# A decoder block on one core: the softmax maxima's bf16 parts move from VectorE to GpSimd, the output gets a staging buffer of its own, and all five instruction orders are replaced

## The chip, the core and the metric

The kernel runs on one core of a Trainium2 chip. A core has a matrix engine (TensorE, PE in the rows; PEld is its weight load), a vector engine (VectorE, DVE), an activation engine (ScalarE, ACT), a general engine (GpSimd, POOL) and a queue engine that issues the DMAs (SyncE, SP). Each engine works through its own list of instructions in order, and semaphores hold an instruction back until what it needs is there. The metric is the time of one execution on the device in microseconds; lower is better.

## What is computed

One post-norm decoder layer over 8 sequences of 128 tokens and 256 channels, all in float32 outside the feed-forward weights:

```
x = layernorm(x + lightning_attention(x))        # 16 heads, per-head decay, rmsnorm and gate, output projection
x = layernorm(x + cross_attention(x, ctx, mask)) # 16 heads of width 8, softmax over 256 keys
x = layernorm(x + ffn(x))                        # ternary weights, silu(gate) * up, rms_norm, projection
# cross attention, channel-first: q = Wq x + bq, k = Wk ctx + bk, v = Wv ctx + bv
#   scores[t, s] = q[:, t] . k[:, s] * 8**-0.5 ; softmax over s ; out = v softmax
```

The softmax needs, for each head, batch and query, the maximum over the 256 keys.

## The kernel before, in words

The work is cut into four pairs of sequences (n) and eight batches (b = 2n, 2n + 1). Each engine has a function for every stage, and a table `ORDER` holds, for each engine, the written-out list of stages with their indices; `schedule()` reads it and the engine's code calls the functions in that order. Nothing else sets the order of the work. The three figures behind HEADSUM, WO, GATE and the like are the pair and the span of batches.

The stages that matter here:

- `W_CAST`, `W_SUM`, `W_HAT`, `W_ROUND`, `W_PUT` c: the feed-forward weights come in 12 chunks of 128x512. ACT casts a chunk, PE sums its groups, ACT copies the scale out (L984), DVE makes the ternary values (L1163 to L1169), POOL rounds them (L1434, L1435), ACT puts them in place (L992).
- `Q_PROJ` to `GATE_PROJ`, `SC`, `HEADSUM`, `SPREAD`, `WO`, `NORM1` n: the first attention. ACT and DVE first sort wq and wk by head (`SORT_Q`, L913, L1115).
- `XK`, `XV`, `QX` n: projections of the cross attention. Queries and keys are split by POOL (`split`, L1364 to L1422) in three bf16 parts, written to DRAM and gathered by SP (`STACK_K`, `STACK_Q`) in stacks `q_st`, `k_st`, so that one bf16 matmul of 54 rows gives a float32-like product.
- `DOTS b g`, g = 0 to 7: PE computes the scores of two heads in the order query by key (L758), DVE reduces them to their maxima (L1270) into `row_max`. PE has one pair of banks for them, so it waits for the reduction before the next.
- `MAXT b half`: DVE splits the negated maxima of a half in three bf16 parts, in four dependent operations on 128x16 (128x32 for batch 0, which has one part only); L1281 to L1284, 15 times in all. PE turns the parts (L770), ACT copies them to `max_t` (L1014), SP writes them by three DMAs in rows of `q_st` (L550).
- `EXP b g`: PE computes the scores again in the order key by query, now with the maxima's rows in the product (L783, waits for the three DMAs), ACT takes the exponentials of two heads at once (L1007), PE multiplies them with the values (`AV`, L803). Again PE waits for ACT before the next.
- `DEN`, `MIX`, `STATS2`, `NORM2` b: division by the sums, with POOL's `widen` (L1364, `rden_wide`), residual sum (L1510, L1512) and normalization.
- `X2T`, `UP n f`, `HID`, `DOWN n j`, `SSQ`, `FIN`, `STORE` n: the feed-forward block of a pair. PE turns x2 (L848), `UP` computes gate and up halves (L870), ACT takes tanh (L1067), DVE multiplies, ACT and POOL split the hidden values in two parts (L1077, L1530), `DOWN` multiplies them (L892), `FIN` on DVE (L1340) forms the sum and its statistics, ACT normalizes (`STORE`, L1044) and SP stores (L555).
- `KEEP`, `KEEP_END`: matmuls on zeros that keep PE at work (L581, L587).

Before the change, the output `y3` lies in the buffer `hid[0]`, which is also the first hidden tile of the next pair. So the tanh of `UP n 0` on ACT waits until the store of the pair before has been written:

```
y3 = hid[0][:, :].rearrange("p (b e) -> p b e", b=2)
...
                if n and f == 0:
                    act.wait_ge(out_wr, 16 * n)
```

The functions that the change touches, with the line numbers of the profile:

## Time and profile before

| what | value |
|---|---|
| median of 3 runs | 314.41 us |
| lowest and highest | 310.21 and 317.16 us |
| the profiled execution's own time | 314.87 us |
| its span, first to last instruction | 313.1 us |
| instructions in the profile | 6913 |
| mean granted TensorE clock | 0.946 of full speed |

The rows further down are from that one profiled execution; their times count from the first instruction of the span. A bracket behind a row of a timeline is the idle time of the engine just before it and what ended it. The granted clock is 1.00 at 2.4 GHz and 0.50 at 1.2 GHz.

### The profile page before, as it was taken

The numbers are of one execution on the slowest core, as the hardware profiler recorded it, in microseconds if no ns is written. First come the engines' busy times: TensorE is split into PE (matmuls) and PEld (weight loads), VectorE is DVE, ScalarE is ACT, GpSimd is POOL, SyncE is SP. The second block draws the span as 40 slices with busy tenths as digits, with TensorE's granted clock in tenths as the row PEclk, the third lists the DMA queues.
The fourth block names the chain that finished last, engine by engine and source line by source line (L and its number), as shares of the span: only waits on it lengthen the run. The fifth ranks groups of instructions, "written<-read, shape, count | busy, mean of one in ns | idle before, by whom it ended". The sixth has DMA issues, their size and how long they took to land.

```text
span 313.1 us, 6913 instructions
## 1 busy us (share of the span) xinstructions
PE 270.1 (86%) x2458; PEld 179.4 (57%) x2470; DVE 224.5 (72%) x381; ACT 164.5 (53%) x270; POOL 165.3 (53%) x293
## 2 busy tenths in 40 slices
PE   6989787989498899888989998989998799995980
PEld 3766564646254455655557665547764467583970
DVE  4667589598997878796877868788877876224562
ACT  6624403444543665572456655575666668843531
POOL 4865647884862187330647576444644501675242
PEclk9999999799667799999999999999999999997895
DMA  5542234704350031123123223123212110000001
GB/s 166 160 150 59 68 88 105 209 0 122 131 153 3 4 96 43 29 60 83 31 67 106 64 62 95 35 78 78 59 37 55 33 37 3 1 2 0 33 2 35
DMA packets 24604, 20.69 MB, mean 66 GB/s; under 512 B 5506, under 2 KB 19962, under 8 KB 24570
## 3 DMA queue, kind: packets, MB, share of 16 engines
q1 hardware_dynamic: 24570, 20.24, 23.7%
q8 instruction: 20, 0.33, 0.4%
q14 instruction: 14, 0.11, 0.1%
...
## 4 chain that ended last, share of the span: by engine, by line
PE 53%; DVE 10%; issue 6%; ACT 5%; POOL 4%; SPq 2%; DMA 1%; ACTq 0%; POOLq 0%; DVEq 0%
PE work_ps L870 8%; PE av_ps L803 7%; PE sum_ps L892 5%; PE dots_ps L758 5%; PE logit_ps L783 4%; ACT e_all L1007 3%; DVE row_max L1270 2%; PE work_ps L829 2%; PE work_ps L661 2%; PE work_ps L832 2%; PE sum_ps L601 2%; SPq L412 2%; PE logit_ps L581 1%; PE work_ps L743 1%; PE dots_ps L870 1%
## 5 line engine op out<-in xcount | busy, mean ns | idle before, releaser
L1270 DVE TENSOR_REDUCE row_max<-dots_ps 128x4 f32<-128x1024 f32 x64 | 78.1, 1220 | 14.6 <-PE dots_ps L758 13.7
L1007 ACT ACTIVATE e_all<-logit_ps 128x1024 f32<-128x1024 f32 x64 | 65.3, 1020 | 34.7 <-PE logit_ps L783 19.3
L1530 POOL TENSOR_TENSOR hl<-hid,hh 128x512 fp32r<-128x512 f32 x14 | 17.9, 1280 | 33.1 <-ACT hh L1077 30.0
L803 PE MATMUL av_ps<-e_all,v_pad 128*32 128x256 f32 x512 | 34.2, 385 | 0.0
L758 PE MATMUL dots_ps<-k_st,q_st 54*128 54x256 bf16 x256 | 25.8, 280 | 5.7 <-DVE row_max L1270 5.5
L870 PE MATMUL work_ps<-x2h,wgu_s 128*128 128x256 f32 x112 | 30.0, 304 | 0.5 <-DVE xq_s L1251 0.2
L783 PE MATMUL logit_ps<-q_st,k_st 57*128 57x256 bf16 x256 | 25.4, 277 | 4.2 <-ACT e_all L1007 3.2
L870 PE MATMUL work_ps<-x2l,wgu_s 128*128 128x256 f32 x112 | 28.2, 288 | 0.0
L870 PEld LDWEIGHTS work_ps<-x2h,wgu_s 128*128 128x128 f32 x112 | 22.1, 198 | 5.5 <-issue 3.9
L870 PEld LDWEIGHTS work_ps<-x2l,wgu_s 128*128 128x128 f32 x112 | 22.2, 198 | 0.0
L661 PE MATMUL work_ps<-q_s,k_m 32*128 32x128 f32 x224 | 18.4, 308 | 4.3 <-ACT k_m L951 1.8
L758 PEld LDWEIGHTS dots_ps<-k_st,q_st 54*128 54x128 bf16 x256 | 7.8, 95 | 24.6 <-DVE row_max L1270 11.3
L661 PEld LDWEIGHTS work_ps<-q_s,k_m 32*128 32x128 f32 x224 | 15.5, 208 | 8.8 <-issue 5.0
L803 PEld LDWEIGHTS av_ps<-e_all,v_pad 128*32 128x32 f32 x512 | 13.4, 109 | 11.9 <-issue 6.1
L1180 DVE TENSOR_TENSOR sT<-work_ps,decay 128x1024 f32<-128x1024 f32 x14 | 17.1, 1221 | 3.8 <-PE work_ps L661 3.0
L581 PE MATMUL logit_ps<-still 128*128 128x512 bf16 x52 | 17.3, 440 | 2.6 <-POOL still L1367 1.1
L783 PEld LDWEIGHTS logit_ps<-q_st,k_st 57*128 57x128 bf16 x256 | 9.5, 96 | 13.9 <-ACT e_all L1007 5.5
L892 PE MATMUL sum_ps<-wp_s,hh 128*128 128x256 f32 x64 | 17.4, 306 | 0.0
L1316 DVE SCALAR_TENSOR_TENSOR hid<-hid,work_ps 128x512 f32<-128x512 f32 x13 | 8.9, 686 | 10.0 <-ACT hid L1067 9.8
L892 PE MATMUL sum_ps<-wp_s,hl 128*128 128x256 f32 x64 | 15.7, 279 | 0.0
L1364 POOL TENSOR_SCALAR rden_wide<-rden 128x256 f32<-128x256 f32 x8 | 3.2, 405 | 21.3 <-DVE rden L1290 19.2
L1067 ACT ACTIVATE hid<-work_ps 128x512 f32<-128x512 f32 x13 | 7.8, 597 | 12.7 <-PE work_ps L870 8.2
...
## 6 DMA issues: line engine op xcount, KB each, us to landing
...
```

Of the source, the lines that this page charges most:

```text
L581: mm(logit_ps[1][:, :], still[:, 0:P], still[:, :], start=True, stop=True)
L661: last = mm(score_bank(n, u)[1][:, k * P:(k + 1) * P], k1_m[i][rows, at], q1_s[rows, at], start=True, stop=True)
L758: last = mm(dots_ps[r][:, tc * D:(tc + 1) * D], q_st[b % 2][rows, SLOT_OF[g], tc * P:(tc + 1) * P], k_st[b % 2][rows, SLOT_OF[g], :], star ...
L783: last = mm(logit_ps[r][:, half * D:(half + 1) * D], k_st[c % 2][rows, SLOT_OF[g], half * P:(half + 1) * P], q_st[c % 2][rows, SLOT_OF[g], ...
L803: last = mm(av_ps[32 * j:32 * j + 32, o * D:(o + 1) * D], v_pad[c % 3][:, half, 8 * r + SLOT_OF[2 * q + m], :], e_s[(4 * q + 2 * m + r) % ...
L870: last = mm(ps[:, k * NB:(k + 1) * NB], wgu_s[:, c, row:row + P], part[:, c, :], start=at == 0, stop=at == len(steps) - 1)
L892: last = mm(sum_ps[:, beta * D:(beta + 1) * D], part[j % 2][:, k, beta * N:(beta + 1) * N], wp_s[:, 2 * j + k, :], start=j == 0 and beta = ...
L1007: fn(e_all[:, at:at + 1024], logit_pair[:, :], ACT.Exp, scale=DOT_SCALE).then_inc(exp_made, 2)
L1180: v.tensor_tensor(sT_all[:, (u % 4) * 512:(u % 4 + 2) * 512], score_banks(n, u), decay[:, u % 4:u % 4 + 2, :].rearrange("p g c -> p (g c)" ...
L1270: v.tensor_reduce(maxima, dots_pair[:, :].rearrange("p (r a s) -> p r a s", r=2, a=2), AX.X, ALU.max).then_inc(max_made, 2)
L1316: v.scalar_tensor_tensor(out=h, in0=h, scalar=1.0, in1=ps[:, :], op0=ALU.add, op1=ALU.mult).then_inc(h_gated, 1)
L1530: g.tensor_tensor(flat(hl[j % 2]), hid_of(n, j), flat(hh[j % 2]).bitcast(F32), ALU.subtract).then_inc(h_split, 1)
```

## The change

Three things change in the code. First, `maxT` moves from DVE's program to POOL's. It now takes five operations instead of four: negated cast, remainder, cast, remainder, cast; the first two parts are the same numbers with the sign handled on the way, and the wait for `max_made` and for PE's former transposition goes with it. Second, `y3` gets a buffer of its own; the tanh of `UP n 0` no longer waits for `out_wr`, and `FIN n` on DVE does. Third, all five lists in `ORDER` are replaced; the stages in them are the same, but for MAXT's engine. Of the lists, the lines that the text below speaks of:

```diff
@@ -75,88 +75,88 @@
...
     "sync": """
-        LOAD_LD, LOAD_WQ, LOAD_T 0, LOAD_WK, LOAD_M, LOAD_W, LOAD_LATE, LOAD_X 0, LOAD_C 0, LOAD_WO, LOAD_MASK 0, MASK_OUT, LOAD_RAW, LOAD_T 1,
...
+        LOAD_WQ, LOAD_LD, LOAD_T 0, LOAD_WK, LOAD_W, LOAD_LATE, LOAD_C 0, LOAD_M, LOAD_MASK 0, LOAD_X 0, LOAD_WO, LOAD_RAW, W_CAST 0, LOAD_T 1,
...
     "tensor": """
...
-        DOTS 0 0, W_SUM 3, KEEP 26, KEEP 27, HEADSUM 1 0 2, KEEP 28, DOTS 0 1, Q_PROJ 2, W_SUM 4, K_PROJ 2, G_PROJ 2, GATE_PROJ 2, SPREAD 1 0 2,
...
-        KEEP 56, KEEP 57, W_SUM 10, MAXT 0 0, SC 2 3, KEEP 58, DOTS 1 1, EXP 0 0, QX 1 0 2, DOTS 1 2, EXP 0 1, SC 2 4, EXP 0 2, EXP 0 3, DOTS 1 3,
...
-        UP 2 5, MAXT 7 1, EXP 7 2, UP 2 6, EXP 7 3, UP 2 7, EXP 7 4, EXP 7 5, DEN 6, EXP 7 6, EXP 7 7, DOWN 2 1, MIX 6, AV_LAST 7, DOWN 2 2, DEN 7,
-        KEEP_END 0, DOWN 2 3, KEEP_END 1, MIX 7, KEEP_END 2, KEEP_END 3, SSQ 2, KEEP_END 4, X2T 3, KEEP_END 5, KEEP_END 6, KEEP_END 7, UP 3 0, UP 3 1,
...
+        KEEP 25, DOTS 0 0, KEEP 26, KEEP 27, HEADSUM 1 0 2, DOTS 0 1, Q_PROJ 2, W_SUM 4, K_PROJ 2, G_PROJ 2, GATE_PROJ 2, DOTS 0 2, SPREAD 1 0 2,
...
+        KEEP 57, W_SUM 9, KEEP 58, DOTS 1 1, W_SUM 10, MAXT 0 0, SC 2 3, DOTS 1 2, EXP 0 0, QX 1 0 2, EXP 0 1, SC 2 4, W_SUM 11, DOTS 1 3, EXP 0 2,
...
+        KEEP_END 0, DOWN 2 2, MIX 7, SSQ 2, DOWN 2 3, KEEP_END 1, KEEP_END 2, KEEP_END 3, KEEP_END 4, KEEP_END 5, X2T 3, KEEP_END 6, KEEP_END 7,
+        KEEP_END 8, UP 3 0, UP 3 1, UP 3 2, UP 3 3, UP 3 4, UP 3 5, UP 3 6, DOWN 3 0, UP 3 7, DOWN 3 1, KEEP_END 9, KEEP_END 10, KEEP_END 11,
...
     "scalar": """
-        DECAY 0, SORT_Q, DECAY 1, SORT_K, Q_PROJ 0, DECAY 2, DECAY 3, G_PROJ 0, K_PROJ 0, V_PROJ 0, GATE_PROJ 0, K_SILU 0, W_CAST 0, GATE 0 0 1,
...
-        X2T 3, STORE 2, UP 3 0, UP 3 2, HID 3 1, UP 3 4, HID 3 3, UP 3 6, HID 3 5, HID 3 7, STORE 3
+        SORT_Q, DECAY 0, DECAY 1, SORT_K, Q_PROJ 0, G_PROJ 0, DECAY 2, K_PROJ 0, DECAY 3, GATE_PROJ 0, V_PROJ 0, K_SILU 0, W_CAST 0, W_CAST 1,
...
+        UP 3 0, STORE 2, UP 3 2, HID 3 1, UP 3 4, HID 3 3, UP 3 6, HID 3 5, HID 3 7, STORE 3
...
     "vector": """
...
-        WO 0 0 1, Q_SILU 1, HEADSUM 0 1 2, NORM1 0 0 1, SC 1 0, QX_BIAS 0 0 1, V_SILU 1, SPREAD 0 1 2, SC 1 1, WO 0 1 2, SC 1 2, W_HAT 1, NORM1 0 1 2,
-        SC 1 3, QX_BIAS 0 1 2, W_HAT 2, GATE 1 0 2, DOTS 0 0, HEADSUM 1 0 2, W_HAT 3, W_HAT 4, K_SILU 2, Q_SILU 2, DOTS 0 1, SPREAD 1 0 2, DOTS 0 2,
...
+        SPREAD 0 0 1, WO 0 0 1, HEADSUM 0 1 2, W_HAT 1, SC 1 0, NORM1 0 0 1, V_SILU 1, QX_BIAS 0 0 1, SPREAD 0 1 2, SC 1 1, WO 0 1 2, SC 1 2,
+        NORM1 0 1 2, SC 1 3, QX_BIAS 0 1 2, W_HAT 2, GATE 1 0 2, DOTS 0 0, HEADSUM 1 0 2, W_HAT 3, DOTS 0 1, W_HAT 4, K_SILU 2, Q_SILU 2, DOTS 0 2,
...
     "gpsimd": """
...
+        XK_BIAS 1, W_ROUND 7, W_ROUND 8, MAXT 0 0, W_ROUND 9, W_ROUND 10, QX_BIAS 1 0 2, MAXT 1 0, HEADSUM 2 0 2, V_PAD 1 0, MAXT 1 1, XK_BIAS 2,
+        DEN 0, MAXT 2 0, V_PAD 1 1, W_ROUND 11, MAXT 2 1, MIX 0, V_PAD 2 0, DEN 1, STATS2 0, MIX 1, STATS2 1, WO 2 0 2, MAXT 3 0, QX_BIAS 2 0 2,
+        HID 0 1, HEADSUM 3 0 2, HID 0 3, SQ_ADD 0 1, MAXT 3 1, HID 0 5, SQ_ADD 0 2, XK_BIAS 3, DEN 2, MAXT 4 0, SQ_ADD 0 3, HID 0 7, MIX 2, MAXT 4 1,
+        SSQ 0, STATS2 2, V_PAD 2 1, DEN 3, FIN 0, MIX 3, STATS2 3, WO 3 0 2, MAXT 5 0, QX_BIAS 3 0 2, HID 1 1, MAXT 5 1, HID 1 3, SQ_ADD 1 1,
+        V_PAD 3 0, V_PAD 3 1, SQ_ADD 1 2, HID 1 5, HID 1 7, SQ_ADD 1 3, DEN 4, MAXT 6 0, MIX 4, SSQ 1, MAXT 6 1, STATS2 4, FIN 1, DEN 5, MIX 5,
+        STATS2 5, MAXT 7 0, HID 2 1, MAXT 7 1, HID 2 3, SQ_ADD 2 1, HID 2 5, DEN 6, SQ_ADD 2 2, HID 2 7, MIX 6, SQ_ADD 2 3, DEN 7, STATS2 6, MIX 7,
...
@@ -303,7 +303,7 @@
         def hid_of(n, j):
             return hid_last[j - 2] if n == PAIRS - 1 and j >= 2 else hid[j % 2][:, :]
 
-        y3 = hid[0][:, :].rearrange("p (b e) -> p b e", b=2)
+        y3 = sb("y3_s", [P, 2, D])[:, :, :]
...
@@ -1060,8 +1060,6 @@
 
                     act.wait_ge(h_split, 4 * n + j - 1)
                     act.wait_ge(hsq_made, 4 * n + j - 1)
-                if n and f == 0:
-                    act.wait_ge(out_wr, 16 * n)
                 if n == 0 and f == 0:
                     act.wait_ge(w_made, W_CHUNKS)
...
-            def maxT(b, half):
-
-                first, units = turned_units(b, half)
-                w = 2 * units
-                dve.wait_ge(max_made, XH * b + first + units)
-                if b or half:
-                    dve.wait_ge(maxT_mm, turned(b, half) - 1)
-                maxima, left = row_max[b % 2][:, 2 * first:2 * first + w], max_r[:, 0:w]
-                part = [max_p[:, k * w:(k + 1) * w] for k in range(3)]
-                after(v.tensor_scalar(part[0], maxima, -1.0, None, ALU.mult))
-                after(v.scalar_tensor_tensor(out=left, in0=maxima, scalar=-1.0, in1=part[0], op0=ALU.mult, op1=ALU.subtract))
-                after(v.tensor_copy(part[1], left))
-                v.tensor_tensor(part[2], left, part[1], ALU.subtract).then_inc(max_split, 1)
...
             def fin(n):
                 dve.wait_ge(down_mm, 4 * (n + 1))
                 dve.wait_ge(inv3_made, n + 1)
+                if n:
+                    dve.wait_ge(out_wr, 16 * n)
                 for beta in range(2):
                     v.scalar_tensor_tensor(out=y3[:, beta, :], in0=sum_ps[:, beta * D:(beta + 1) * D], scalar=inv3[:, beta:beta + 1],
                                            in1=x2_s[n % 2][:, beta, :], op0=ALU.mult, op1=ALU.add).then_inc(down_used, 1)
...
+            def maxT(b, half):
+                first, units = turned_units(b, half)
+                w = 2 * units
+                pool.wait_ge(max_made, XH * b + first + units)
+                if b or half:
+                    pool.wait_ge(maxT_mm, turned(b, half) - 1)
+                maxima, left = row_max[b % 2][:, 2 * first:2 * first + w], max_r[:, 0:w]
+                part = [max_p[:, k * w:(k + 1) * w] for k in range(3)]
+                after(g.tensor_scalar(part[0], maxima, -1.0, 0.0, ALU.mult, ALU.add))
+                after(g.tensor_tensor(left, maxima, part[0], ALU.add))
+                after(g.tensor_scalar(part[1], left, -1.0, 0.0, ALU.mult, ALU.add))
+                after(g.tensor_tensor(left, left, part[1], ALU.add))
+                g.tensor_scalar(part[2], left, -1.0, 0.0, ALU.mult, ALU.add).then_inc(max_split, 1)
```

## Rows read from the trace of the kernel before

**Rows 1.** The page: busy time of each engine, share of the span, instructions.
```profile
PE 270.1 (86%) x2458; PEld 179.4 (57%) x2470; DVE 224.5 (72%) x381; ACT 164.5 (53%) x270; POOL 165.3 (53%) x293
```

**Rows 2.** Windows: stretch, length, busy PE, PEld, DVE, ACT, POOL; clock, DMA share, GB/s.
```profile
0.00:50.00 50.00, 42.42 (x358) 29.66 (x362) 33.21 (x65) 19.99 (x45) 31.13 (x81) 1.00 0.40 114
50.00:101.00 51.00, 41.51 (x286) 24.91 (x285) 44.11 (x66) 23.69 (x44) 35.39 (x50) 0.84 0.38 105
101.00:270.00 169.00, 155.10 (x1599) 99.59 (x1601) 130.33 (x216) 103.81 (x153) 79.07 (x133) 0.99 0.20 54
270.00:313.10 43.10, 31.03 (x228) 25.28 (x226) 16.80 (x35) 16.98 (x29) 19.75 (x30) 0.84 0.04 13
```

**Rows 3.** Waits of PE, 101 to 270 us: total us, times, longest.
```profile
PE dots_ps L758 <- DVE row_max L1270: 4.7, 7, 1.3
PE logit_ps L783 <- ACT e_all L1007: 3.0, 8, 1.1
...
PE work_ps L840 <- POOL rden_wide L1364: 1.0, 2, 0.6
```

**Rows 4.** Windows at the low clock (columns as in rows 2).
```profile
98.60:105.00 6.40, 6.40 (x47) 2.76 (x49) 4.94 (x7) 1.02 (x1) 2.01 (x2) 0.50 0.02 4
...
286.00:292.40 6.40, 6.06 (x24) 4.85 (x25) 1.40 (x5) 2.39 (x5) 1.29 (x4) 0.50 0.12 41
```

**Rows 5.** Windows, max_p's instructions alone, 101 to 270 us: PE, PEld, DVE; clock, DMA, GB/s.
```profile
101.00:270.00 169.00, 3.27 (x14) 1.38 (x14) 15.08 (x56) 0.99 0.20 54
```

**Rows 6.** Timeline: start, length, engine, line; last half's chain, PE's turn of its parts.
```profile
261.33 0.17 DVE L1284 TENSOR_TENSOR max_p<-max_r,max_p 128x16 bf16<-128x16 f32 x1
...
263.99 0.24 PE L770 MATMUL work_ps<-ident_b,max_p 128*48 128x128 bf16 x1
```

**Rows 7.** Timeline around 210.5 us: POOL and DVE beside each other.
```profile
210.44 1.17 POOL L1420 TENSOR_TENSOR xq_s<-xq_s,xq_parts 128x512 f32<-128x512 f32 x1
...
210.62 1.02 DVE L1284 TENSOR_TENSOR max_p<-max_r,max_p 128x16 bf16<-128x16 f32 x1
```

**Rows 8.** Timeline of PE: the first transposition of maxima.
```profile
97.14 0.23 PE L770 MATMUL work_ps<-ident_b,max_p 128*96 128x128 bf16 x1 [1.14 <-ACT sq_sum L984]
```

**Rows 9.** Timeline of PE at 248 us: a wait for DVE.
```profile
248.44 0.39 PE L758 MATMUL dots_ps<-k_st,q_st 54*128 54x256 bf16 x4 [1.29 <-DVE row_max L1270]
```

**Rows 10.** Groups by form: count | busy us, mean ns | idle before, releaser.
```profile
L1444 POOL TENSOR_TENSOR rgt<-rgt,ms 128x16 f32<-128x16 f32 x6 | 1.5, 249 | 0.5
...
L1270 DVE TENSOR_REDUCE row_max<-dots_ps 128x4 f32<-128x1024 f32 x64 | 78.1, 1220 | 14.6 <-PE dots_ps L758 13.7 <-issue 0.5
```

**Rows 11.** Timeline of POOL: a step of 16 columns beside DVE's rounding.
```profile
26.97 0.66 POOL L1443 TENSOR_TENSOR rgt<-rg 128x16 f32<-128x16 f32 x1
```

**Rows 12.** Groups by form on POOL (columns as in rows 10).
```profile
L1530 POOL TENSOR_TENSOR hl<-hid,hh 128x512 fp32r<-128x512 f32 x14 | 17.9, 1280 | 33.1 <-ACT hh L1077 30.0 <-issue 3.1
...
L1364 POOL TENSOR_SCALAR rden_wide<-rden 128x256 f32<-128x256 f32 x8 | 3.2, 405 | 21.3 <-DVE rden L1290 19.2 <-issue 2.1
```

**Rows 13.** Timeline of PE: the first projection.
```profile
6.06 3.63 PE L601 MATMUL sum_ps<-xT_s,wq_t 128*128 128x256 f32 x8 [1.31 <-ACT wq_t L913]
```

**Rows 14.** Timeline of DVE: the idle stretch ahead of chunk 4.
```profile
61.83 0.29 DVE L1163 TENSOR_SCALAR sq_sum<-sq_sum 128x512 bf16<-128x512 bf16 x1 [2.64 <-ACT sq_sum L984]
```

**Rows 15.** Timeline of PE: the transposition ahead of the last up-projections.
```profile
286.16 1.12 PE L848 MATMUL work_ps<-ident,x_s 128*128 128x128 f32 x4 [2.84 <-ACT x_s L1039]
```

**Rows 16.** Chain that ended last: start, length, what (16 matmuls of UP 3 each).
```profile
288.73 3.76 PE work_ps L870 x16
292.49 2.01 PE dots_ps L870 x16
```

**Rows 17.** Timeline of ACT, SP and DVE: stores and what waits for them.
```profile
291.42 0.60 ACT L1067 ACTIVATE hid<-work_ps 128x512 f32<-128x512 f32 x1 [2.29 <-DMA out<-hid]
...
202.32 0.41 SPq L555 DMA_DIRECT2D out<-hid  x1
...
240.00 0.86 DVE L1340 SCALAR_TENSOR_TENSOR hid<-sum_ps,inv,x_s 128x256 f32<-128x256 f32 x2
```

More of the change, by code:

```diff
@@ new lines @@
+        SSQ 0, DOTS 5 0, AV_LAST 3, DOWN 0 3, MAXT 4 1, EXP 4 0, DEN 3, DOTS 5 1, XV 3, MIX 3, DOTS 5 2, EXP 4 1, WO 3 0 2, EXP 4 2, EXP 4 3,
+        DOTS 5 3, X2T 1, EXP 4 4, DOTS 5 4, QX 3 0 2, DOTS 5 5, EXP 4 5, UP 1 0, UP 1 1, EXP 4 6, MAXT 5 0, EXP 4 7, DOTS 5 6, UP 1 2, UP 1 3,
+        DOTS 5 7, AV_LAST 4, UP 1 4, DOWN 1 0, EXP 5 0, UP 1 5, DOTS 6 0, UP 1 6, EXP 5 1, DOTS 6 1, DOWN 1 1, UP 1 7, DOTS 6 2, EXP 5 2, MAXT 5 1,
+        DOTS 6 3, DEN 4, DOTS 6 4, EXP 5 3, DOWN 1 2, DOTS 6 5, EXP 5 4, MIX 4, DOTS 6 6, DOWN 1 3, EXP 5 5, MAXT 6 0, DOTS 6 7, SSQ 1, EXP 5 6,
```

120 lines of the change are left out of this document (55 added, 65 removed).

## Prediction, made before the changed kernel ran

> **What bounds the kernel now.** I read the page first: the busy time of each engine [rows 1]. TensorE (PE) is busy 86% of the span, VectorE (DVE) 72%, GpSimd (POOL) 53%. That average hides stages, so I cut the span by windows [rows 2]. Up to 50 us the projections and the first attention pair run in short dependent steps. From 50 to 101 us the feed-forward weights are rounded while the maxima of batch 0 are found; DVE is busy 44.1 of 51 us, and much of PE's work is filler, so DVE is the bound. From 101 to 270 us PE is busy 155.1 of 169 us and DVE 130.3: PE is the bound, and all that a better order can win there is 13.9 us. After that only the last pair's serial tail is left, with PE idle for 12 of 43 us.
>
> What ends PE's idle time between 101 and 270 us stands in the waits [rows 3]: 4.7 us on the row maxima of DVE, 3.0 us on the exponentials of ACT, 1.0 us on POOL's widened reciprocals, and shorter ones. The last view is the granted clock [rows 4]: it is at 0.50 (1.2 GHz) from 98.6 to 105 and from 286 to 292.4 us, while its mean from 101 to 270 is 0.99 (2.4 GHz nearly throughout).
>
> **The maxima leave DVE.** A half's chain is four operations in a row, 15 times. From 101 to 270 us they keep DVE busy for 15.1 us in 56 operations [rows 5], 0.27 us each, although an undisturbed one takes 0.17 [rows 6]. The cause shows at 210.62: the last operation of a chain took 1.02 us and ended just after the POOL subtraction beside it [rows 7]. The Trainium skill (SBUF — State Buffer, section "SBUF: two separate sides") says that DVE and GpSimd hold a shared port pair exclusively for a whole instruction, and the other one waits; by that rule some 5.5 us of the 15.1 are waiting (15.1 less 56 times 0.17), and what moves to POOL can make DVE's two-input operations wait in return. The trace agrees in that row.
>
> What is DVE's time worth? Up to 101 us one wide chain falls, and PE's transposition after it, at 97.14, waited for ACT's sq_sum copy, not for the chain [rows 8]: nothing. Between 101 and 270 us PE waited 4.7 us for DVE's maxima. The largest piece, 1.29 us at 248.44 [rows 9], lies ahead of that half's own chain, so I leave it out: **3.4 us**. Bounds: 0 (another engine ends the same idle time) and 7 (half of PE's 13.9).
>
> **The maxima arrive on POOL.** Five operations, with a hand-over after each. The nearest rows are POOL's Newton steps of 16 columns, 0.25 us with 0.08 between two [rows 10]: 5 × 0.25 + 4 × 0.08 = 1.6 us a half, against 0.17 × 4 and three gaps on DVE. The dear end is a step that ran beside a DVE rounding operation, 0.66 us [rows 11]: 5 × 0.66 + 0.3 = 3.6 us. I take 1.6, as DVE's main load from 101 us on is the reduction out of PSUM, 64 times 1.22 us [rows 10], which reads no second input from SBUF. POOL then stands at 165 + 15 × 1.3 = 185 us, 59%: no bound by its sum.
>
> Is the later result late? In the last half DVE ended the chain at 261.50 and PE turned the parts only at 263.99 [rows 6]: 2.5 us of slack, against 0.9 us more on POOL, or 2.9 at the dear end. What waits behind a chain in POOL's list are the splits for the stacks, the reciprocals' widening, the residual sums and the low halves of the hidden values. POOL idled 21.3 us ahead of its eight widenings and 33.1 us ahead of 14 such subtractions [rows 12], 2.7 and 2.4 us each, both more than 1.6. Cost: nothing; the dear end is rival C.
>
> **The order.** Three moves can be followed in rows.
> (1) SP issues wq ahead of the log decay, and ACT sorts wq ahead of its first exponentials. PE waited 1.31 us for that sorting at 6.06 us [rows 13]; the load moves forward by one DMA issue, and one pair of exponentials leaves its front: **0.5 us**, bounds 0 and 1.3.
> (2) DVE idled 2.64 us ahead of 61.83, waiting for weight chunk 4's scale [rows 14]. The reduction of DOTS 0 1 (1.22 us, rows 10), which came after that chunk, now stands ahead of it, in this hole, in a stage that DVE bounds: **1.2 us**. Bounds -2 and 3: W_HAT 1 now stands ahead of SC 1 0 and of the first normalization and can hold both back by a chunk's 2 us; or it fills holes as well.
> (3) The tail. PE did SSQ 2 and three fillers between MIX 7 and X2T 3, then idled 2.84 us in front of X2T [rows 15]. Now DOWN 2 3 and two more fillers stand there too (DOWN 2 2 has taken DOWN 2 3's place ahead of MIX 7). Eight more matmuls (half of the 16 that take 2.01 us, rows 16) and two fillers are about 1.4 us, so the idle piece shrinks to some 1.4 us, near the size of the one at 248.44 [rows 9], where the clock stayed up. If it stays up here, the first 16 matmuls of UP 3 take 2.01 instead of 3.76 us [rows 16]: **1.8 us**, bounds 0 (it falls all the same) and 2.3 (X2T and fillers too).
> All other moves I count at nothing, plus or minus 3 us: no row tells for or against them.
>
> **The output's own buffer.** The tanh of a pair's first up-projection no longer waits for the store before it. That wait ended one idle stretch only, 2.29 us ahead of 291.42 [rows 17], while PE went on through its next matmuls from 288.73 to past 294.5 without a pause [rows 16]: nothing, upper bound 0.9. In return FIN on DVE waits for the former pair's store, with all of DVE's list behind it. Store 0 was issued at 202.32 and FIN 1 began at 240.00 [rows 17]: long landed, nothing.
>
> **Sum.** 0.5 + 1.2 + 3.4 + 1.8 = 6.9 us. The profiled execution took 314.87 us, 1.8 more than its span: 314.87 - 6.9 = **308.0 us**. It lies 0.46 us above the median of 314.41, far inside the runs' 310.21 to 317.16, so the sum stays as it is. It is 2.0% under the median, just about what a measurement of this kernel can tell from no change.
>
> **Rivals.** (A) PE stays the bound, and DVE's time comes back off the path. For it: PE's idle time is cut into pieces of 0.2 to 1.3 us, and ACT, POOL and the DMA end more of them together than DVE does [rows 3]. Against it: DVE leads that list. Then 0.5 + 1.2 + 1.8 are left at best: 311.4 to 313, say 312 us.
> (B) The clock. If the new order also spares the fall at 98.6, PE's 6.4 busy us there could shrink by 3.2; DVE's 4.94 us are next [rows 4], so 1.5 us at once and as much again from what follows, faster logits and exponentials: 308.0 - 3.0 = 305 us. For it: one more maximum of batch 1 now stands ahead of the transposition. Against it: the fall followed an idle stretch of PE that ended with an ACT copy [rows 8], which is still there.
> (C) Slower: POOL comes last. Place: its list from 101 to 270 us, where a chain that waits for a maximum holds back all behind it. Price: at the dear 3.6 us, less the 2.7 us of idle time, 0.9 us at each of eight widenings, for which PE's MIX waited 1.0 us even before [rows 3], and 3.6 less 2.4 at some six of the subtractions: 7.2 + 7.2 = 14.4 us, against 3.5 us won elsewhere: 325.8 us. It decides from the point where a chain passes 2.7 us. The Trainium skill (GPSIMD Engine Reference, section 4.1 Engine selection) speaks for C: elementwise work belongs on VectorE, with GpSimd at about twice the time for two inputs. The rows here show 0.25 against 0.17 us at 16 columns, nearer to 1.5 times.
> That the change doesn't do what it says is no rival: by the diff the four operations leave DVE's list for good.
>
> **Chances.** Forecast (305.5 to 310.5 us) 0.45, A 0.30, B 0.15, C 0.10. The likeliest is the forecast, so 308.0. The limit of 2% is 308.1 us: B and 0.30 of the forecast fall below it, with 0.02 of A, 0.47; most of A, the forecast's upper third and the near end of C lie within, 0.42; C's rest and a stray fall of the clock, 0.11. The range leaves out C and the far end of B, and takes in A with the unknown moves: 302 to 315.5.
>
> **What would show it.** Right: DVE near 209 us busy and POOL near 185; POOL chains of 1.4 to 1.9 us; PE's waits for DVE's maxima from 101 to 270 us near 1.3 us; logits of batch 0 at 98 to 100.5 us; the clock at 1.00 under UP 3. Wrong: PE waiting over 3 us for POOL, chains over 2.7 us, or a new stretch at 0.50 between 105 and 270 us. If the time from the first logits to the last is unchanged, A holds.

## The result and the profile after

The changed kernel takes 309.38 us in the median of 21 runs, against 314.82 us of the kernel before in 21 runs beside them, a ratio of 0.983. The prediction was 308.0 us, in a range from 302 to 315.5. The ratios from here on compare each kernel's fast runs alone (of the changed kernel 7 of the 21, 303.06 to 307.33 us): for the change 0.9715, with an interval of 0.967 to 0.976. The runs of the changed kernel spread widely with TensorE's mean granted clock: from 303.06 us at 0.965 to 318.30 us at 0.915. The profiled execution took 316.78 us, at 0.915, and is to be read with that in mind.

The page of the changed kernel: busy time and share of the span of each engine, then the granted clock in 40 slices (9 is full speed, 5 is half).

```profile
PE 276.5 (88%) x2459; PEld 182.8 (58%) x2470; DVE 210.2 (67%) x321; ACT 165.6 (53%) x270; POOL 181.6 (58%) x368
...
PEclk9965996599995779999999999999999999999796
```

DVE lost 14.3 us and POOL gained 16.3 us [rows 1], near the 209 and 185 us forecast. The clock falls in the third and fourth slice, in the seventh and eighth and from the thirteenth to the fifteenth. The windows by stage, with the granted clock behind the engines: 0.86 and 0.80 in the first two stages, against 1.00 and 0.84 before [rows 2].

```profile
0.00:50.00 50.00, 42.51 (x292) 29.66 (x297) 31.63 (x60) 21.88 (x48) 29.63 (x74) 0.86 0.39 114
50.00:101.00 51.00, 43.69 (x307) 26.87 (x312) 39.98 (x61) 19.56 (x36) 35.15 (x56) 0.80 0.32 92
101.00:270.00 169.00, 157.09 (x1604) 99.65 (x1602) 121.30 (x165) 103.89 (x155) 94.54 (x207) 0.97 0.21 58
```

What PE waited for from 101 to 270 us (total, times, longest), against [rows 3]:

```profile
PE dots_ps L758 <- DVE row_max L1268: 2.5, 5, 1.2
PE logit_ps L783 <- ACT e_all L1007: 1.9, 3, 1.3
```

The wait for the row maxima fell from 4.7 to 2.5 us, less than to the forecast 1.3; there is none for POOL's parts. The five operations of a chain on POOL, grouped by line (ns min/median/max, first and last start):

```profile
L1490 POOL TENSOR_SCALAR max_p<-row_max x15: 204/206/218, 99.9 to 264.5; 128x16 bf16<-128x16 f32 x14, 128x32 bf16<-128x32 f32 x1
...
L1493 POOL TENSOR_TENSOR max_r<-max_r,max_p x15: 217/218/245, 100.8 to 265.4; 128x16 f32<-128x16 f32 x14, 128x32 f32<-128x32 f32 x1
L1494 POOL TENSOR_SCALAR max_p<-max_r x15: 204/205/218, 101.1 to 265.7; 128x16 bf16<-128x16 f32 x14, 128x32 bf16<-128x32 f32 x1
```

Not one of the 15 was stretched. The last row of a chain starts 1.2 us after the first and takes 0.2 us: 1.4 us a chain, against 1.6 forecast. In the tail PE still idles in front of X2T 3, but shortly:

```profile
289.69 0.66 PE L848 MATMUL work_ps<-ident,x_s 128*128 128x128 f32 x4 [0.95 <-ACT x_s L1039]
...
291.81 0.42 PE L870 MATMUL work_ps<-x2h,wgu_s 128*128 128x256 f32 x1 [0.81 <-ACT x2h L1050]
```

X2T 3 takes 0.66 us instead of 1.12, after 0.95 us of idle time instead of 2.84 [rows 15]. But the clock was at 0.50 from 292.0 to 295.4 us, and the first 16 matmuls of UP 3 take 3.62 us, nearly as long as before (3.76, rows 16). The first tanh waits for them, where it waited for the store before [rows 17]. The row of the chain that ended last, and ACT's timeline:

```profile
291.81 3.62 PE work_ps L870 x16
```

```profile
293.75 0.60 ACT L1065 ACTIVATE hid<-work_ps 128x512 f32<-128x512 f32 x1 [2.77 <-PE work_ps L870]
```

I read each profile of this study in three stretches: up to the start of the first exponential (ACT's first `e_all` operation), from there to the end of the last one, and from there to the end of the span. The 64 exponentials before and after (the last one takes 1.03 us):

```profile
L1007 ACT ACTIVATE e_all<-logit_ps x64: 1002/1023/1032, 102.1 to 274.3; 128x1024 f32<-128x1024 f32 x64
```

```profile
L1007 ACT ACTIVATE e_all<-logit_ps x64: 1002/1024/1027, 109.2 to 278.0; 128x1024 f32<-128x1024 f32 x64
```

| kernel | to the first exponential | first to last | last to the end |
|---|---|---|---|
| before | 102.1 us | 173.2 us | 37.8 us |
| changed | 109.2 us | 169.8 us | 36.0 us |

So the second stretch is 3.4 us and the third 1.8 us shorter, exactly the terms of the sum for them, and the first is 7.1 us longer, where 1.7 us less was forecast. Whether the reasons are as right as these two sizes is what the experiments ask.

### The profile page after: what moved, and what is told of

It reads as the page before. It is cut to its first block, busy times and chain, and to the rows that moved or that the text cites. A ratio compares the mean times of both kernels' runs of the same rounds, so it can differ in the third digit from the quotient of the medians.

```text
span 315.0 us, 6925 instructions
## 1 busy us (share of the span) xinstructions
PE 276.5 (88%) x2459; PEld 182.8 (58%) x2470; DVE 210.2 (67%) x321; ACT 165.6 (53%) x270; POOL 181.6 (58%) x368
## 4 chain that ended last, share of the span: by engine, by line
PE 50%; DVE 7%; issue 6%; POOL 5%; ACT 4%; SPq 2%; DMA 2%; ACTq 0%; POOLq 0%; DVEq 0%
PE av_ps L803 8%; PE work_ps L870 7%; PE dots_ps L758 6%; PE logit_ps L783 5%; PE sum_ps L892 3%; DVE row_max L1268 3%; PE work_ps L661 3%; PE logit_ps L581 2%; PE work_ps L829 2%; PE work_ps L832 2%; ACT e_all L1007 2%; PE work_ps L743 1%; PE work_ps L840 1%; PE work_ps L715 1%; PE sum_ps L626 1%
## 5 line engine op out<-in xcount | busy, mean ns | idle before, releaser
L803 PE MATMUL av_ps<-e_all,v_pad 128*32 128x256 f32 x512 | 34.4, 386 | 0.0
L661 PE MATMUL work_ps<-q_s,k_m 32*128 32x128 f32 x224 | 19.9, 326 | 3.3 <-DVE xk_s L1235 1.2
L661 PEld LDWEIGHTS work_ps<-q_s,k_m 32*128 32x128 f32 x224 | 17.0, 225 | 8.6 <-issue 3.3
L581 PE MATMUL logit_ps<-still 128*128 128x512 bf16 x52 | 18.4, 458 | 4.0 <-issue 1.2
L1300 DVE SCALAR_TENSOR_TENSOR hid<-hid,work_ps 128x512 f32<-128x512 f32 x13 | 8.9, 686 | 14.0 <-ACT hid L1065 13.9
L678 PE MATMUL sum_ps<-sT,v_pad 128*32 128x128 f32 x224 | 12.5, 359 | 3.8 <-DVE v_pad L1149 2.6
```

The costliest lines, as they stand in the source:

```text
L581: mm(logit_ps[1][:, :], still[:, 0:P], still[:, :], start=True, stop=True)
L661: last = mm(score_bank(n, u)[1][:, k * P:(k + 1) * P], k1_m[i][rows, at], q1_s[rows, at], start=True, stop=True)
L678: last = mm(sum_bank(n, beta)[32 * k:32 * k + 32, col:col + N], v1_pad[:, beta, h, :], sT[u % 4][:, k * P:(k + 1) * P], start=h % 2 == 0, ...
L803: last = mm(av_ps[32 * j:32 * j + 32, o * D:(o + 1) * D], v_pad[c % 3][:, half, 8 * r + SLOT_OF[2 * q + m], :], e_s[(4 * q + 2 * m + r) % ...
```

## The experiments

### The maxima put back on VectorE, in the new order

The function of before is back in VectorE's program, and its 15 stages in that list; in the diffs of the lists one stage stands on a line.

```diff
-                pool.wait_ge(max_made, XH * b + first + units)
+                dve.wait_ge(max_made, XH * b + first + units)
...
     "vector": """
...
         DOTS 3 3,
+        MAXT 3 0,
         GATE 3 0 2,
...
         DOTS 4 0,
+        MAXT 3 1,
         DOTS 4 1,
...
     "gpsimd": """
...
         WO 2 0 2,
-        MAXT 3 0,
         QX_BIAS 2 0 2,
...
```

> The changed kernel with one part undone: the maxima's parts are made on VectorE again by the four operations of before, each half's chain behind the reduction that it stood behind before; buffer and all other lists as in the changed kernel. Theory 1 (the move is worth the 3.4 us of the sum): the ratio to the kernel before goes from 0.9715 to about 0.982, the first-to-last logits grow by 3 to 4 us and TensorE's waits for the row maxima by 2 to 3 us. Theory 2 (the order alone won, VectorE's time lies off the path): the ratio stays within 0.005 of 0.9715 and the first-to-last logits within 1 us. Theory 3 (the new lists are only good with the move): above 0.99.

Measured: 0.996 (0.992 to 1.000). Of the change's 2.85% nearly all is gone, 7.7 us. The second stretch takes 173.8 us again, which is 4.0 of them; the rest must lie outside it, most likely ahead of it: the profiles with the new head start their first exponential anywhere from 97.4 to 109.2 us (104.8 here), with the falls of the clock. But the waits from 101 to 270 us are not those that the prediction spoke of:

```profile
PE dots_ps L759 <- DVE row_max L1269: 2.5, 5, 1.3
...
PE work_ps L662 <- DVE sT L1179: 1.2, 1, 1.2
PE work_ps L871 <- DVE hid L1315: 1.2, 2, 1.0
PE work_ps L871 <- DVE xq_s L1250: 0.9, 1, 0.9
```

The wait for the row maxima is 2.5 us, as in the changed kernel. The order set it here, not the engine of the parts. What grew are waits for DVE's other results. The second stretch grew by what theory 1 said, but not in the way that it said, and the ratio is theory 3's (above 0.99): the new lists are good only with the move.

### The move alone, in the old order

```diff
     "gpsimd": """
...
         QX_BIAS 1 0 2,
         HEADSUM 2 0 2,
+        MAXT 1 0,
         W_ROUND 10,
         W_ROUND 11,
         V_PAD 1 1,
+        MAXT 1 1,
         DEN 0,
+        MAXT 2 0,
...
```

> The kernel before with the move alone: GpSimd makes the maxima's parts by the five new operations, put into its old list by the time at which their maxima came; all other lists and the shared output buffer as before. Theory 1 (the move is worth 3.4 us in any order): ratio 0.989, VectorE 15 us less busy, TensorE's waits for row maxima from 101 to 270 us down from 4.7 to about 1.5 us. Theory 2 (VectorE's time lies off the path): ratio 0.997 to 1.003. Theory 3 (GpSimd comes last in a list that was not made for it): over 1.005, with TensorE waiting longer for GpSimd's reciprocals.

Measured: 1.027 (1.020 to 1.034), theory 3 by the ratio, but PE waits for POOL's parts, and for its reciprocals no longer than before (1.0 us). PE's waits from 101 to 270 us:

```profile
PE work_ps L770 <- POOL max_p L1494: 6.0, 3, 3.4
PE dots_ps L758 <- DVE row_max L1270: 4.7, 6, 1.3
```

Two chains make most of the 6.0 us. One starts at 117.77 us, when POOL is through with the Newton steps of HEADSUM 2, and PE has idled 3.45 us for it; the other stands behind V_PAD 1 1, which itself waits for PE's value matmuls. POOL's timeline, and PE's:

```profile
117.19 0.62 POOL L1350 TENSOR_SCALAR rg_wide<-rg 128x512 f32<-128x512 f32 x1
117.77 0.20 POOL L1490 TENSOR_SCALAR max_p<-row_max 128x16 bf16<-128x16 f32 x1
```

```profile
119.21 0.24 PE L770 MATMUL work_ps<-ident_b,max_p 128*48 128x128 bf16 x1 [3.45 <-POOL max_p L1494]
...
131.84 0.24 PE L770 MATMUL work_ps<-ident_b,max_p 128*48 128x128 bf16 x1 [1.98 <-POOL max_p L1494]
```

And the wait for the row maxima is still 4.7 us, with DVE 14.4 us less busy. The same move with both chains a place earlier:

```diff
     "gpsimd": """
...
         QX_BIAS 1 0 2,
+        MAXT 1 0,
         HEADSUM 2 0 2,
-        MAXT 1 0,
         W_ROUND 10,
         W_ROUND 11,
+        MAXT 1 1,
         V_PAD 1 1,
-        MAXT 1 1,
         DEN 0,
...
```

> The move alone again in the lists of before, with two chains placed better on GpSimd: the one of batch 1's first half ahead of the Newton steps that held it for 5 us, the one of its second half ahead of the value padding that waited 5.8 us for TensorE. Theory 1 (VectorE's time lies off the path in the old order, and the 1.027 came from these two places alone): ratio 0.995 to 1.003, from the first exponential to the last 172 to 174 us as before (173.2), TensorE still waiting 4 to 5 us for row maxima, the wait for GpSimd's parts gone. Theory 2 (VectorE's freed time is worth 3.4 us once these places are mended): ratio about 0.989, the stretch about 170 us. Theory 3 (GpSimd is too late in any place): ratio over 1.015.

Measured: 1.002 (0.997 to 1.007), theory 1 by the ratio. The waits for row maxima total 4.7 us there too; those for POOL's parts are down to 1.6 us, not gone. The length of its second stretch (182.9 us) tells nothing, as the clock was at 0.50 from 146 to 163 us. So in the old order DVE's freed time is worth nothing; the move costs 2.7% with two chains in a bad place. One chain took 2.1 us here, with an operation three times as long as the others, beside DVE's `W_HAT`:

```profile
115.78 0.62 POOL L1491 TENSOR_TENSOR max_r<-row_max,max_p 128x16 f32<-128x16 f32 x1
```

Why the 4.7 us stay can be read in the trace of the kernel before. PE and DVE just ahead of the wait at 248.44 [rows 9]:

```profile
246.54 0.39 PE L758 MATMUL dots_ps<-k_st,q_st 54*128 54x256 bf16 x4
```

```profile
247.07 1.22 DVE L1270 TENSOR_REDUCE row_max<-dots_ps 128x4 f32<-128x1024 f32 x1
```

The last of these four score matmuls ended at 246.93; 0.14 us later the reduction began, as soon as those do that find DVE idle, and PE waited through its 1.22 us. Five of the seven waits, 3.9 of the 4.7 us, are of this kind: the reduction starts 0.12 to 0.14 us behind the scores, and DVE's load has no part in them. What shows is the reduction's own length, where PE's list has too little other work ahead of the next `DOTS`; the order alone changes that. In the other two the reduction came 0.44 and 0.90 us behind the scores.

### VectorE's time alone, in the new order

```diff
+            def max_again(b, half):
...
+                maxima, left = row_max[b % 2][:, 2 * first:2 * first + w], again_r[:, 0:w]
+                part = [again_p[:, k * w:(k + 1) * w] for k in range(3)]
+                after(v.tensor_scalar(part[0], maxima, -1.0, None, ALU.mult))
...
+                after(v.tensor_tensor(part[2], left, part[1], ALU.subtract))
...
     "vector": """
...
         DOTS 3 3,
+        AGAIN 3 0,
         GATE 3 0 2,
...
```

> The changed kernel, maxima made on GpSimd as there, with the four old operations put on VectorE once more as pure load: they read the same row maxima at the places of before and write to a scratch buffer that nobody reads. The output is unchanged; the work is extra. Theory 1 (with the new order VectorE's 15 us are worth 3 to 5 us, whoever waits for the parts): the stretch from the first exponential to the last grows from 169.5 to 173 to 174 us as with the maxima put back on VectorE (173.8), ratio 0.983 to 0.996. Theory 2 (it is where the parts come from, and not VectorE's time): the stretch stays within 1 us of 169.5, ratio 0.97 to 0.976.

Measured: 1.020 (1.014 to 1.027), where the changed kernel beside it had 0.985 (0.976 to 0.994, below). The ratio lies above theory 1's. In this profile the clock stood at 0.50 from 139 to 153 us, which is in the second stretch's 180.3 us; so I compare only what comes after it, from the first exponential of batch 3 to the end of the last one. ACT's rows, of the changed kernel and of the loaded one:

```profile
180.65 1.02 ACT L1007 ACTIVATE e_all<-logit_ps 128x1024 f32<-128x1024 f32 x1 [0.93 <-PE logit_ps L783]
...
278.01 1.03 ACT L1007 ACTIVATE e_all<-logit_ps 128x1024 f32<-128x1024 f32 x1 [0.29 <-issue]
```

```profile
182.86 1.02 ACT L1010 ACTIVATE e_all<-logit_ps 128x1024 f32<-128x1024 f32 x1 [0.98 <-PE logit_ps L786]
...
283.19 1.03 ACT L1010 ACTIVATE e_all<-logit_ps 128x1024 f32<-128x1024 f32 x1 [0.29 <-issue]
```

That is 278.01 + 1.03 - 180.65 = 98.4 us against 101.4, the lower end of theory 1's 3 to 5 us. The same stretch in the other profiles of the study, worked out in the same way:

| order behind the head | where the parts are made | batch 3 to the last exponential |
|---|---|---|
| old | DVE (before; with the new tail; with two head moves; with fillers) | 100.9, 100.9, 101.0, 100.9 us |
| old | POOL (first placing) | 101.3 us |
| old | POOL (a place earlier; clock at 0.50 from 201 to 204 us) | 102.9 us |
| new | POOL (changed; again; with the old head; two with fillers) | 98.4, 98.4, 98.4, 98.3, 98.5 us |
| new | POOL, and DVE loaded as before | 101.4 us |
| new | DVE (clock at 0.50 from 246 to 249 us) | 101.9 us |

The table settles it. Neither the new order with DVE's old load nor the old order without it is faster; the two together save 2.5 us here. The ratios say the same less sharply, as they hold the head with its falls of the clock. And what the load brings back is waits for several results of DVE, not for the maxima alone:

```profile
PE dots_ps L761 <- DVE row_max L1271: 4.2, 6, 1.5
...
PE work_ps L873 <- DVE hid L1314: 1.4, 2, 1.2
PE work_ps L873 <- DVE xq_s L1252: 1.0, 1, 1.0
PE sum_ps L604 <- DVE ms L1196: 1.0, 1, 1.0
```

### How much room a chain has on GpSimd

```diff
+                after(g.tensor_scalar(again[0], maxima, -1.0, 0.0, ALU.mult, ALU.add))
...
+                after(g.tensor_scalar(again[2], spare, -1.0, 0.0, ALU.mult, ALU.add))
                 after(g.tensor_scalar(part[0], maxima, -1.0, 0.0, ALU.mult, ALU.add))
```

> The changed kernel with GpSimd's chain made twice as long: the five operations are done once on a scratch buffer that nobody reads, then for real, 2.9 us a chain instead of 1.45. The output is unchanged; the work is extra, 15 x 1.45 = 22 us more on GpSimd (204 us). Theory 1 (a chain has 2.4 to 2.7 us of room, as the idle time ahead of GpSimd's other work says): from the first exponential to the last 169 to 171 us, TensorE's wait for GpSimd's parts and reciprocals from 101 to 270 us at most 2 us, ratio within 0.008 of the changed kernel's (0.9715 and 0.985). Theory 2 (GpSimd is already close to coming last, as in the 1.027 of the move alone): the stretch grows to 175 us or more, TensorE waits over 5 us for GpSimd, ratio over 1.0.

Measured: 305.45 to 314.42 us in four runs, against 312.79 to 316.53 of the kernel before; no interval comes out of that, so I go by the profile. The second stretch takes 171.5 us, between the two theories and just above the first one's 171; batch 3 to the last 100.4 us, 2.0 more than the changed kernel. PE now waits for POOL's parts, 1.4 us:

```profile
PE work_ps L771 <- POOL max_p L1501: 1.4, 2, 0.8
PE work_ps L841 <- POOL rden_wide L1351: 0.6, 1, 0.6
```

A chain of 1.4 us is not waited for, one of 2.9 begins to cost. The point from which rival C was to decide, 2.7 us, lies between the two.

### The two moves of the head alone

```diff
     "sync": """
+        LOAD_WQ,
         LOAD_LD,
-        LOAD_WQ,
...
     "scalar": """
+        SORT_Q,
         DECAY 0,
-        SORT_Q,
...
     "vector": """
...
         W_HAT 3,
+        DOTS 0 1,
         W_HAT 4,
         K_SILU 2,
         Q_SILU 2,
-        DOTS 0 1,
...
```

> The kernel before with two moves of the head alone: wq is loaded and sorted first (two swaps at the start of the lists of the queues and of ScalarE), and VectorE reduces the maxima of the second head pair of batch 0 ahead of weight chunk 4. Theory 1 (the two terms of the sum): TensorE's wait for the sorting at 6 us shrinks from 1.31 to about 0.8 us, the eighth reduction of batch 0 ends about 1.2 us earlier against the first one (36.0 us instead of 37.2), ratio about 0.995. Theory 2 (neither counts, the stage is paced by the weight chunks): 37 to 38 us, ratio 0.998 to 1.003. Theory 3 (the reduction that goes first is the main gain of the change ahead of 101 us): 34.5 us or less, as in the changed kernel (32.9 to 34.3).

Measured: 1.000 (0.996 to 1.004), theory 2 by the ratio. PE's first projection waits as long as before [rows 13], but now for the load of x:

```profile
6.07 0.48 PE L601 MATMUL sum_ps<-xT_s,wq_t 128*128 128x256 f32 x1 [1.33 <-DMA xT_s<-in_xT]
```

The reduction of DOTS 0 1 does stand ahead of chunk 4 now and fills the hole there, as DVE's timeline shows:

```profile
62.73 1.22 DVE L1270 TENSOR_REDUCE row_max<-dots_ps 128x4 f32<-128x1024 f32 x1
```

But the eighth reduction starts at 93.81 us, against 93.69 in the kernel with the old head and the new tail (below), whose clock fell at the same times. From the end of the first reduction to the end of the eighth it is 35.3 us, even less than theory 1's 36.0, but 35.2 in that other kernel, without the two moves. That one still had a hole of 0.99 us ahead of chunk 4, so the hole's time was not on the path.

### The tail alone

```diff
-        y3 = hid[0][:, :].rearrange("p (b e) -> p b e", b=2)
+        y3 = sb("y3_s", [P, 2, D])[:, :, :]
...
     "tensor": """
...
         AV_LAST 7,
-        DOWN 2 2,
         DEN 7,
         KEEP_END 0,
-        DOWN 2 3,
-        KEEP_END 1,
+        DOWN 2 2,
         MIX 7,
-        KEEP_END 2,
-        KEEP_END 3,
         SSQ 2,
+        DOWN 2 3,
+        KEEP_END 1,
+        KEEP_END 2,
+        KEEP_END 3,
         KEEP_END 4,
+        KEEP_END 5,
         X2T 3,
...
     "scalar": """
...
         X2T 3,
-        STORE 2,
         UP 3 0,
+        STORE 2,
...
```

The rest of the two tails is that of the changed kernel too.

> The kernel before with the output's own buffer and the new order of the tail alone: TensorE's list from the last value matmul on and ScalarE's from the last transposition on are those of the changed kernel. Theory 1 (the refilled tail keeps the clock up and is worth 1.8 us): ratio 0.994, the first 16 matmuls of the last up-projection take about 2.0 us instead of 3.76, and from the last exponential to the end it takes 51.5 us instead of 53.2. Theory 2 (the clock falls there all the same): ratio 0.998 to 1.002, 3.7 us for those matmuls.

Measured: 0.992 (0.987 to 0.996): theory 1, and larger. From the end of the last exponential to the end of the span it takes 34.4 us, against 37.8 (the 53.2 us of the expectation count from an earlier exponential, at 259.9). The first 16 matmuls of UP 3 take 2.07 us. PE's timeline, the chain that ended last, and ACT's timeline:

```profile
289.25 0.66 PE L848 MATMUL work_ps<-ident,x_s 128*128 128x128 f32 x4 [0.95 <-ACT x_s L1039]
...
291.37 0.36 PE L870 MATMUL work_ps<-x2h,wgu_s 128*128 128x256 f32 x1 [0.81 <-ACT x2h L1050]
```

```profile
291.37 2.07 PE work_ps L870 x16
```

```profile
292.57 0.60 ACT L1065 ACTIVATE hid<-work_ps 128x512 f32<-128x512 f32 x1 [2.03 <-PE work_ps L870]
```

From the last exponential up to 308 us the clock was 1.00. The first tanh of the pair waits for PE's up-projection, where it waited for the store before [rows 17]. The buffer alone was not run: what of the 3.4 us is its share, with the tanh ahead of the store on ACT, stays open.

### The old head under the new order

All five lists have the order of before up to the first `DOTS`; of VectorE's, the stages that matter below:

```diff
     "vector": """
...
         HEADSUM 0 1 2,
-        W_HAT 1,
-        SC 1 0,
         NORM1 0 0 1,
-        V_SILU 1,
+        SC 1 0,
         QX_BIAS 0 0 1,
+        V_SILU 1,
         SPREAD 0 1 2,
         SC 1 1,
         WO 0 1 2,
         SC 1 2,
+        W_HAT 1,
         NORM1 0 1 2,
...
```

> The changed kernel with the order of before up to the first maxima of the cross attention (all five lists), the new order behind it. Theory 1 (the new head is worth the 0.5 us of the sum): ratio about 0.973, the first reduction of maxima ends at most 1 us later. Theory 2 (the new head costs time, as its TensorE idles longer between 16 and 55 us and the clock falls there, as the profile of the changed kernel shows at 19.5 and at 50 us): ratio 0.95 to 0.965, the first reduction ends up to 9 us earlier than in that profile. Theory 3 (the new head is worth more than thought): over 0.98.

Measured: 0.970 (0.960 to 0.980), the changed kernel's own ratio within the interval, which holds theory 1 and reaches into theory 2: six runs from 304.07 us at a mean clock of 0.964 to 312.02 at 0.941. In its profile the first reduction ends at 54.8 us, against 65.7 in the first profile of the changed kernel. The changed kernel was profiled again:

> The changed kernel as it is, profiled again beside the others, for where its head ends when the clock is left alone. Theory 1 (the new head is as good as the old one but for the falls of the clock in that one profile): the first reduction of maxima ends at 54 to 57 us as in the changed kernel with the old head (54.8), the first exponential starts at 98 to 100 us, and the time is 302 to 306 us. Theory 2 (the new head itself is later): the first reduction ends at 60 us or later at a clock of 1.00 up to 45 us, and the first exponential starts at 104 us or later.

Measured: 0.985 (0.976 to 0.994), and neither theory: 309.67 us in the profile, first reduction at 59.8 us, first exponential at 103.0. The clock was 1.00 up to 42 us and 0.54 from 42 to 57. What the new head does with the clock up shows the kernel with the long chain, whose lists are the same: first reduction at 53.9, first exponential at 97.4 us. PE's rows and the windows of both, this kernel first:

```profile
42.78 0.79 PE L715 MATMUL logit_ps<-wo_s,og 128*128 128x256 f32 x1 [1.85 <-DVE og L1201]
```

```profile
42.00:57.00 15.00, 13.30 (x94) 8.57 (x95) 9.28 (x15) 1.93 (x5) 6.44 (x13) 0.54 0.32 94
```

```profile
42.14 0.48 PE L716 MATMUL logit_ps<-wo_s,og 128*128 128x256 f32 x1 [1.84 <-DVE og L1202]
```

```profile
42.00:57.00 15.00, 13.43 (x128) 9.16 (x131) 12.78 (x21) 4.77 (x10) 10.43 (x21) 1.00 0.52 138
```

The same idle piece ahead of the same matmul (on two chips of the same kind): with one the clock fell for 14 us, after the other it stayed. The new head is not later by its order; it has a piece of idle time that the old one had not, after which the clock may fall. All five profiles of the new head without fillers have this piece, of 1.83 to 1.85 us, and in four of them the clock fell within 1.1 us of its end; none with the old head has it. On DVE W_HAT 1 now stands ahead of the results that this matmul waits for; that this makes the piece was not tried alone.

### Fillers, in the new order and in the old

Filler matmuls on zeros in five idle pieces of PE, under the old head with the new order behind it:

> A version meant to be faster: the changed kernel with the old head (ratio 0.970, first exponential at 98.6 us) and 23 more filler matmuls, 4 ahead of SC 0 0, 3 ahead of W_SUM 3, 2 ahead of W_SUM 7, 11 ahead of SC 2 1 and 3 ahead of MAXT 0 0, each in a place where TensorE idled 0.6 to 2.6 us ahead of a fall of the clock. Theory 1 (the falls at 18, 54, 84 and 96 us follow these idle pieces, and fillers in them keep the clock up): no fall at 18 and 84 us, the first exponential at 95 to 97 us, ratio 0.955 to 0.965, and runs closer together than with the old head alone (304.1 to 312.0 us). Theory 2 (fillers come too late or hold up the work behind them): the falls stay or move, the first exponential at 99 us or later, ratio 0.97 or more.

```diff
     "tensor": """
...
         XK 0,
+        KEEP 8,
+        KEEP 9,
+        KEEP 10,
+        KEEP 11,
         SC 0 0,
-        KEEP 8,
+        KEEP 12,
         SC 0 1,
...
```

The other 19 stand in the same way ahead of W_SUM 3, W_SUM 7, SC 2 1 and MAXT 0 0, with the later ones numbered anew; the next two kernels have theirs in the same form.

Measured: 0.959 (0.953 to 0.966), 300.92 us in the median, four runs from 300.25 to 303.81. It is faster than both kernels: theory 1, though the first exponential, at 97.4 us, comes just after its 97. The clock, in 40 slices, of this kernel:

```profile
PEclk9999999999999999999999999999999999999997
```

With its own head the changed kernel gains less:

> The changed kernel with its own head and 32 more filler matmuls: 4 ahead of SC 0 0, 4 ahead of SC 0 1, 8 ahead of WO 0 1 2 (where TensorE idled 1.85 us at 42.8 us and the clock stood at 0.50 for 14 us after it), 2 ahead of W_SUM 7, 11 ahead of SC 2 1 and 3 ahead of MAXT 0 0. Theory 1 (the new head loses its time to these falls alone): clock 1.00 from 42 to 56 us, the first reduction of maxima ends at 54 to 57 us instead of 59.8, the first exponential at 95 to 98 us instead of 103.0, ratio 0.955 to 0.965. Theory 2 (the new head is late by its order): the first reduction ends at 59 us or later even at clock 1.00.

Measured: 0.967 (0.961 to 0.972), 303.42 us, just above theory 1. The eight fillers ahead of WO 0 1 2 came too late: PE idled 2.06 us in front of the first of them, and the clock stood low from 42 to 47 us; the first reduction ends at 57.6 us, the first exponential starts at 98.6. Neither theory holds whole.

Last, the counterpart that takes the clock out of the comparison:

> The kernel before, nothing of the change, with 33 more filler matmuls ahead of 101 us in TensorE's own idle pieces: 4 ahead of SC 0 0, 2 ahead of W_SUM 3, 3 ahead of HEADSUM 1 0 2, 8 ahead of SC 2 0, 11 ahead of W_SUM 8, 5 ahead of MAXT 0 0. It is the counterpart of the changed kernel with the old head and fillers (ratio 0.959): the head's order is the same, so that the two differ by the move, the buffer and the order behind the head, with the clock up in both. Theory 1 (the change is worth about 4 us in the middle and 2 to 3.4 us in the tail, and the rest of 0.959 is the clock): ratio 0.978 to 0.99, first exponential at 97 to 99 us, from there to the last 173 us, tail 37 to 38 us. Theory 2 (the fillers alone give all of it, the change nothing): 0.955 to 0.965. Theory 3 (the gain of the changed kernel ahead of 101 us comes from its order, and fillers do nothing for the old one): 0.99 to 1.005, first exponential at 101 us or later.

Measured: 0.991 (0.986 to 0.997), 310.28 us, just inside theory 3's range and a little above theory 1's. The first exponential, at 100.7 us, lies between the two; the other two stretches, 171.6 and 37.4 us, speak for theory 1. The windows of this kernel and of the one with the old head and fillers, cut at their first and last exponential:

```profile
0.00:100.70 100.70, 87.54 (x676) 54.81 (x686) 76.99 (x131) 44.04 (x89) 67.84 (x130) 0.98 0.38 110
100.70:272.30 171.60, 157.70 (x1638) 102.12 (x1640) 130.15 (x218) 107.88 (x158) 81.94 (x136) 1.00 0.20 53
272.30:309.70 37.40, 25.48 (x180) 21.27 (x181) 15.52 (x33) 12.78 (x23) 16.84 (x27) 0.83 0.04 15
```

```profile
0.00:97.40 97.40, 83.98 (x670) 53.40 (x680) 75.63 (x129) 43.63 (x89) 67.26 (x133) 1.00 0.37 107
97.40:265.30 167.90, 157.32 (x1634) 101.92 (x1636) 116.62 (x160) 108.43 (x158) 97.84 (x209) 1.00 0.21 58
265.30:299.70 34.40, 23.18 (x181) 19.56 (x181) 15.68 (x33) 12.88 (x24) 16.90 (x27) 0.94 0.05 16
```

Here the heads have one order, and the clock is up through the second stretch of both. Between the two lie 3.3 us up to the first exponential, 3.7 between the exponentials and 3.0 in the tail, 10.0 us together; in ratios 0.959 / 0.991 = 0.968. The 3.7 us belong to the order behind the head with the move. The 3.3 us are not the order's alone: the kernel before has ten more fillers there, and its clock was still at 0.50 from 91.9 to 95.4 us. PE's busy time in the second stretch is the same to 0.4 us (157.70 and 157.32): the 3.7 us are idle time that went, 13.9 down to 10.6 us, and 0.4 of work.

The tail of this last kernel also shows what a better clock alone does in the old order. Here are its first 16 matmuls of UP 3, from the chain that ended last, and its first tanh:

```profile
285.73 2.44 PE work_ps L872 x16
```

```profile
288.42 0.60 ACT L1069 ACTIVATE hid<-work_ps 128x512 f32<-128x512 f32 x1 [2.29 <-DMA out<-hid]
```

The matmuls are 1.3 us faster than before, yet the tail is only 0.4 us shorter (its later fall of the clock began 3 us sooner, which may hide some). The tanh still waits for the store: it begins 16.1 us after the last exponential, as in the kernel before, and 16.1 or 16.2 us in all five profiles with the shared buffer, whatever the clock. With the buffer of its own it begins after 14.0 us where the clock stayed up and after 14.6 or 14.7 where it fell.

## Why the prediction came out as it did, point by point

- **The sum** of 6.9 us lies between the 5.4 us of the two medians (314.82 - 309.38) and the 9.0 us of the ratio (2.85% of 314.82), and under the 10.0 us between the two kernels with fillers. Its terms did not all hold: two were nothing, one was too small, and a gain ahead of the first exponential was not in it, so that the sum comes near is partly luck.
- **The maxima leave DVE, 3.4 us.** The size was right (3.4 us in the profile, 3.7 with the clock up), the step behind it wrong. It read PE's 4.7 us of waits for row maxima as what DVE's load costs, but 3.9 of them are the reduction's own length, with DVE on time. These waits are 4.7 us in the old order with the parts on either engine, and 2.5 us in the new order with the parts on either engine (4.2 where DVE carries the old load besides POOL's chains). DVE's load and the order count only together: the move alone 1.002, the order with the buffer but without the move 0.996, all together 0.9715 (0.985 where it was run again). Where the order uses DVE's freed time is not traced to single stages. So rival A (DVE's time lies off the path) is what the old order would have given, and the last test named in the prediction, the time from the first logits to the last, could not tell the move from the order.
- **The maxima arrive on POOL, nothing.** Right, and the 1.6 us a chain was near: 1.4. The Trainium skill (GPSIMD Engine Reference, section 4.1 Engine selection) puts two-input operations at about twice VectorE's time; here 0.22 us stand against 0.17 [rows 6], 1.3 times. By the Trainium skill's rule on the shared port pair (SBUF — State Buffer, section "SBUF: two separate sides") an operation beside a VectorE one with two inputs may be held up; none was in the changed kernel, 204 to 245 ns throughout. In the move alone with better places one took 0.62 us beside such an operation, close to the dear end's 0.66; there the trace agrees with that rule. Rival C did not come, but is real: two chains in a bad place made the move alone 2.7% slower.
- **The head, 0.5 and 1.2 us.** Both terms were nothing. A wait that ended with the sorting of wq now ends with the load of x at the same time: the step overlooked what was late next. The 2.64 us hole of DVE [rows 14] was idle time off the path: the eighth reduction came no earlier.
- **All other moves, nothing, plus or minus 3 us.** That may be too little on the good side: up to 3.3 us ahead of the first exponential between the two kernels with fillers, not freed of the clock and not traced to a single stage here. The bounds of the second move had a fear, that W_HAT 1 ahead of SC 1 0 holds something back by 2 us: the 1.85 us piece at WO 0 1 2 fits it in place and size, untried, and what follows hangs on the clock: the first reduction ended at 53.9 us in one profile and at 59.8 in another.
- **The tail, 1.8 us.** The idle piece shrank to 0.95 us, near the forecast 1.4. Where the clock then stayed up, the tail was 3.0 to 3.4 us shorter, beyond the upper bound of 2.3. In the profile of the changed kernel the 1.8 us came out by luck: the clock fell under UP 3 all the same (3.62 us for the 16 matmuls), which the prediction put at 0. The clock there is worth 1.6 us (36.0 against 34.4 us), near the term; the rest is the tail's order and the buffer. The buffer was put at nothing, with 0.9 as its upper bound, because PE went on without a pause. But the tanh was held: without the store's wait it begins 1.4 us sooner even at the low clock, and 2.2 us at the high one. How much of the tail that is worth by itself stays open, as the buffer was not run alone.
- **The clock, rival B.** Logits at 98 to 100.5 us and no stretch at 0.50 behind 105 us were named as signs, and the profile showed 109.2 us and a stretch from 108 to 115. The change spared no fall ahead of the first exponential. Fillers did, and gave 300.92 us.
